# Recommendation model with two target-attention poolings: set-up, TensorE's counts and tail rebuilt

**Trace summary.** How to read it: one execution, slowest core, us unless ns; L and a number is a source line. 1 busy time by engine, 2 the same in 40 slices (tenths; PEclk the granted TensorE clock), 3 DMA queues, 4 the chain that set the end, 5 groups by cost and what they waited for, 6 DMA issues and landing times.

```text
span 397.3 us, 21360 instructions
## 1 busy us (share of the span) xinstructions
PE 333.7 (84%) x9058; PEld 206.6 (52%) x9058; DVE 251.2 (63%) x1213; ACT 173.5 (44%) x281; POOL 189.3 (48%) x210
## 2 busy tenths in 40 slices
PE   3404749797989989999999999999999999999753
PEld 2402425353655556555656656666665665666422
DVE  2791134364768767767767777777777777777350
ACT  1401314343545545545545555555555554555201
POOL 2690334443545575555555556556555543333300
PEclk9999978898999999999999999999999999999865
DMA  5114796486496796796696797797787777770000
GB/s 160 40 20 130 241 303 212 117 241 207 113 285 176 226 291 191 216 281 204 202 295 195 219 282 207 216 285 213 222 262 228 230 233 229 231 216 7 2 2 1
DMA packets 51393, 75.76 MB, mean 191 GB/s; under 512 B 36380, under 2 KB 38816, under 8 KB 51360
## 3 DMA queue, kind: packets, MB, share of 16 engines
q1 hardware_dynamic: 50096, 74.90, 63.8%
q10 hardware_dynamic: 1264, 0.48, 0.6%
HBM read 67.13 MB, written 2.24 MB: 175 GB/s over the span
## 4 chain that ended last, share of the span: by engine, by line
PE 67%; SPq 13%; DMA 8%; issue 5%; POOL 3%; DVE 2%; ACT 1%; ACTq 0%; POOLq 0%; DVEq 0%
PE x L692 13%; PE x L666 10%; PE x L713 10%; PE sc L728 9%; PE x L683 8%; SPq L251 6%; PE sc L722 4%; PE x L676 4%; PE x L659 3%; DMA cb<-bias_parts 3%; PE x L704 2%; SPq L241 2%; DMA X<-in_tokens_t 2%; PE x L753 2%; SPq L244 1%
## 5 line engine op out<-in xcount | busy, mean ns | idle before, releaser
L613 POOL TENSOR_TENSOR Hm<-H,M 128x800 f32<-128x800 f32 x64 | 110.4, 1725 | 168.1 <-issue 120.3
L383 ACT ACTIVATE G<-x 128x800 f32<-128x800 f32 x128 | 107.3, 838 | 156.2 <-PE x L666 147.4
L528 DVE CUSTOM_DVE_ANT_0 junk<-sc,X 128x200 f32<-128x200 f32 x512 | 151.6, 362 | 24.2 <-PE sc L728 24.2
L520 DVE SCALAR_TENSOR_TENSOR H<-x,ratio,G 128x400 f32<-128x400 f32 x128 | 75.3, 630 | 100.3 <-ACT G L391 100.3
L692 PE MATMUL x<-X,W 64*32 64x200 f32 x2048 | 79.6, 353 | 9.9 <-issue 5.2
L692 PEld LDWEIGHTS x<-X,W 64*32 64x32 f32 x2048 | 44.9, 143 | 53.4 <-issue 49.9
L391 ACT ACTIVATE G<-x 128x400 f32<-128x400 f32 x128 | 57.5, 501 | 30.5 <-PE x L713 30.5
L713 PE MATMUL x<-G,BD 64*32 64x400 f32 x1024 | 62.4, 505 | 2.3 <-issue 2.3
L666 PE MATMUL x<-X,W 64*32 64x200 f32 x2048 | 61.4, 342 | 3.0 <-issue 3.0
L683 PE MATMUL x<-X,W 64*64 64x200 f32 x1024 | 56.2, 336 | 0.5 <-issue 0.5
L728 PE MATMUL sc<-Hm,W3s 32*64 32x400 f32 x1024 | 56.3, 505 | 0.0
(11 more groups left out here) (93 smaller groups left out, 149.5 us busy)
## 6 DMA issues: line engine op xcount, KB each, us to landing
X<-in_tokens_t SPq DMA_DIRECT2D x64, 800.0 KB, 5.5
M<-mask_rows SPq DMA_DIRECT2D x32, 400.0 KB, 4.5
W<-Wc SPq DMA_DIRECT2D x160, 36.0 KB
mask_rows<-Mc SPq DMA_DIRECT2D x2, 700.0 KB
cb<-bias_parts SPq DMA_DIRECT2D x42, 9.0 KB
cb<-bias_parts SPq DMA_DIRECT2D x42, 4.5 KB
bias_parts<-C3a SPq DMA_DIRECT2D x2, 192.0 KB, 2.5
big<-in_cbig ACTq DMA_DIRECT2D x1, 333.5 KB, 3.0
```

Of the source, the lines that this page charges most:

```text
L383: nc.scalar.activation(G1[:, s % 2, a].rearrange("p (n m) -> p n m", n=2), x1[:, :, 0:W2C], ACT.Silu).then_inc(silu1_done, 1)
L520: nc.vector.scalar_tensor_tensor(out=H2[:, t % 2, half], in0=x2[:, b, 0:W2C], scalar=ratio[:, A_2:A_2 + 1], in1=G2[:, t % 2, half], op0=AL ...
L528: last = nc.vector.tensor_tensor_reduce(out=junk[:, u], in0=sc[:, 2 * c + a, b * L:b * L + L], in1=X[:, t % RX, u * L:u * L + L], scale=1. ...
L613: nc.gpsimd.tensor_tensor(Hm[:, t % 2], H2[:, t % 2], M2[:, t // TM % RM, t % TM], ALU.mult).then_inc(hm_done, 1)
```

**Old kernel.**

| | before |
|---|---|
| median of 3 runs | 397.69 us (396.12 to 399.14) |
| the profiled execution, its own time | 399.09 us |
| its span | 397.3 us |
| TensorE matmul busy | 333.7 us (84%) |
| VectorE busy | 251.2 us (63%) |
| GpSimd busy | 189.3 us (48%) |
| ScalarE busy | 173.5 us (44%) |
| granted TensorE clock, mean | 0.956 |

**Reference program.**

```python
def din_attention(target, seq, length, p):          # seq: 2048 x 200 x 16
    t = broadcast(target)
    inp = concatenate([t, seq, t - seq, t * seq])   # 64 values a token
    h = dice(inp @ aW1 + ab1, aal1)                 # 16
    h = dice(h @ aW2 + ab2, aal2)                   # 8
    score = where(position < length, h @ aW3 + ab3, 0)
    return einsum('bl,bld->bd', score, seq)

pool1, pool2 = din_attention(target1, seq1, ...), din_attention(target2, seq2, ...)
emb = concatenate([user, pool1, target1, pool2, target2])
y = sigmoid(dice(dice(emb @ mW1 + mb1) @ mW2 + mb2) @ mW3 + mb3)
```

**Change tried.** The three-part split of the second layer's bias moves from GpSimd to VectorE, and the first layer's is interleaved with it. Tile 0's first-layer parts are copied from SBUF to SBUF as well as stored. The masks are made by 32 tensor-scalar instructions instead of four tensor-tensor ones, eight of them early. Three loads of X are issued at the start; the queue's order of weights, masks, X and biases is new; parameters of the head are loaded at slots 10 to 39 instead of 4 to 15. TensorE fetches registers for counts ahead, waits for the next tile's loads before a score, and its head is reordered: each layer for both blocks before the next, the last pooled term by itself, and the blocks in separate PSUM regions. The output is stored from two queues.

```diff
@@ set-up, SyncE
+            for c in range(2):
+                sp.dma_start(lens2[c:P:2], ...).then_inc(lens_in, 16)
             sp.wait_ge(big_in, 16)
             sp.wait_ge(k8_in, 16)
-            load_x(0)
-            sp.wait_ge(c3a_ready, PARTS)
+            for t in range(3):
+                load_x(t)
+            sp.wait_ge(zeroed, 3)
+            sp.wait_ge(c3a_ready, 1)
+            for r in range(2):
+                sp.dma_start(cb1[64 * r:64 * r + 2 * PARTS, 0, 0], C3a[0:2, r]).then_inc(cb_first, 16)
             for c in range(2):
                 sp.dma_start(bias1_dram[c]..., C3a[c:P:2]...).then_inc(bias1_stored, 16)
-            sp.wait_ge(c3b_ready, PARTS)
+            sp.wait_ge(c3b_ready, 1)
             sp.dma_start(bias2_dram..., C3b[:]...).then_inc(bias2_stored, 16)
-            sp.wait_ge(zeroed, 3)
-            sp.wait_ge(bias_stored, 48)
-            for part in range(2):
-                load_biases(0, part)
-            load_x(1)
-            sp.wait_ge(mask_ready, 4)
+            sp.wait_ge(bias1_stored, 32)
+            for r in range(2):
+                sp.dma_start(cb1[64 * r:64 * r + 2 * PARTS, 0, 1:TC], bias1_dram[:, r, :, 1:TC]).then_inc(cb_second, 16)
+            sp.wait_ge(bias2_stored, 16)
+            load_biases(0, 1)
+            sp.wait_ge(mask_ready, 1)
             for c in range(2):
                 sp.dma_start(mask_dram[c]...[0:8], Mc[c:16:2]...).then_inc(mask_stored, 16)
-            for half in range(2):
-                spread_weights(1, half)
+            spread_weights(1, 0)
             sp.wait_ge(mask_stored, 32)
-            load_masks(0)
-            load_x(2)
+            for group in range(2):
+                load_masks(group)
+            for t in range(3, 5):
+                load_x(t)
+            spread_weights(1, 1)
+            for part in range(2):
+                load_biases(1, part)
             for c in range(2):
                 sp.dma_start(mask_dram[c]...[8:], Mc[16 + c:P:2]...).then_inc(mask_stored, 16)
-            for part in range(2):
-                load_biases(1, part)
...
-                if s == 4:
-                    late_parameters()
-                if 8 <= s < 16:
-                    load_users(s - 8)
+                if 10 <= s < 19:
+                    late_parameters(s - 10)
+                if 24 <= s < 40:
+                    load_users(s - 24)
@@ ScalarE
-            act.wait_ge(c_done, 1)
-            for b in range(2):
-                nc.scalar.activation(Cf2[:, b], x2..., ACT.Identity).then_inc(c2_evac, 1)
-            for t in range(TW):
+            def first_weights(t):
                 act.wait_ge(wc_ready, t + 1)
...
+            for t in range(2):
+                first_weights(t)
...
+                    if s == 0 and a == 0:
+                        first_weights(2)
@@ VectorE: early, ahead of c1_done, then the parts
+            def masks(lo, hi):
+                for v in range(lo, hi):
+                    for g in range(4):
+                        for r in range(2):
+                            last = nc.vector.tensor_scalar(Mc[:, v // 2, g, v % 2, r * L:r * L + L], iota[:],
+                                                           lensf[:, v, 4 * r + g:4 * r + g + 1], None, ALU.is_lt)
+                return last
...
+            dve.wait_ge(lensf_ready, 1)
+            masks(0, 1)
...
+            dve.wait_ge(c_done, 1)
+            for b in range(2):
+                ins = nc.vector.tensor_tensor(Cf2[:, b]..., x2[:, b, 0:P]..., cadd..., ALU.add)
+                ins.then_inc(c2_evac, 1)
+            dve.wait_ge(c2_evac, 2)
...
+            for b in range(2):
+                ins = nc.vector.tensor_tensor(of_c2(2)[:, b], rest[:, b], of_c2(1)[:, b], ALU.subtract)
+            ins.then_inc(c3b_ready, 1)
...
-            for a in range(2):
-                for b in range(2):
-                    nc.vector.tensor_tensor(Mc[:, a, :, b, :]..., big[:, C_IOTA:C_IOTA + L]...,
-                        lensf[:, 2 * a + b, :]..., ALU.is_lt).then_inc(mask_ready, 1)
+            masks(1, 4).then_inc(mask_ready, 1)
@@ GpSimd
-            pool.wait_ge(c2_evac, 2)
-            nc.gpsimd.tensor_tensor(Cf2..., Cf2..., cadd..., ALU.add).then_inc(pool_chain, 1)
-            for part in range(PARTS):
-                ...
-                nc.gpsimd.tensor_copy(C3b[:, :, :, part], flat).then_inc(c3b_ready, 1)
-                ...
@@ TensorE
-                    counts[per_turn, known] = pe.alloc_register(f"count_{per_turn}_{known}")
-                    pe.reg_mov(counts[per_turn, known], turn * per_turn + known)
-                return pe.snap(counts[per_turn, known])
+                    counts[per_turn, known] = turn * per_turn + known
+                    pe.to_reg(counts[per_turn, known])
+                return counts[per_turn, known]
...
+            def wait_for_loads(s, turn=None):
+                ...
+                pe.wait_ge(x_in[s % RX], tokens)
+                if s >= TW and s % TW == 0:
+                    pe.wait_ge(w_in[s // TW % RW], spread)
+                if s < 2:
+                    pe.wait_ge([cb_first, cb_second][s], 32)
+                elif s % TC == 0:
+                    pe.wait_ge(cb_in[s // TC % RC], biases)
...
                     layer2(t)
+                    count(2 * s + 1, turn, 12), count(s - 2, turn, 6), count(s - 1, turn, 6)
...
                     layer1_wide(s, 1)
-                if s == NT:
-                    ...
-                    head1(0)
+                    if TW <= s + 1 < NT:
+                        wait_for_loads(s + 1, turn)
...
                     score(t)
+                    if turn is not None and s + 1 < TW + TURN:
+                        count(2 * s, turn, 12), count(2 * s + 2, turn, 12), count(s + 1, turn, 6)
+                if s == NT:
+                    ...
+                    head1(0, [None, 0, 1, 2, 3, 4]).then_inc(hid1_done, 1)
+                    pe.wait_ge(h2_done, 2 * NT)
+                    head1(1, [None, 0, 1, 2, 4])
...
-            pe.wait_ge(h2_done, 2 * NT)
-            head2(0)
             pe.wait_ge(ttr_done, NT)
-            head1(1)
-            head3(0)
-            head2(1)
-            pe.wait_ge(ytanh, 1)
-            head3(1)
+            head1(1, [3]).then_inc(hid1_done, 1)
+            for n in range(2):
+                head2(n)
+            for n in range(2):
+                head3(n)
```

More of the change, by code:

```diff
@@ L131, in build @@
         lensf = sb("lensf", [P, 4, NG])
+        iota = sb("iota", [P, L], BF16)
         tT = sb("tT", [P, NT * NU])
@@ L202, in build @@
         m_in = [sem(f"m_in{k}") for k in range(RM)]
-        bias_stored, mask_stored, y_stored = sem("bias_stored"), sem("mask_stored"), sem("y_stored")
-        dve_chain, pool_chain = sem("dve_chain"), sem("pool_chain")
+        bias1_stored, bias2_stored, mask_stored, y_stored = (
+            sem(n) for n in ("bias1_stored", "bias2_stored", "mask_stored", "y_stored"))
+        cb_first, cb_second, lensf_ready = sem("cb_first"), sem("cb_second"), sem("lensf_ready")
+        dve_chain = sem("dve_chain")
         dall_ready, t_done, ts_ready, small_done, dj_ready, bdc_ready, c_done = (
@@ L224, in loads_of_weights, with loads_of_biases, store_rows @@
             return group // RW + (group % RW > 0)
-        hid1 = x1[:, :, 0:256]
-        hid2 = x2[:, 0, 0:256]
-        hid3 = x2[0:NG, 1, 0:256]
-        block = ctx.enter_context(nc.Block())
+        def loads_of_biases(group):
+            return 64 * (group // RC + 1) - (32 if group % RC == 0 else 0)
+        hid1 = [x1[:, :, 0:HCOLS[1]], x2[:, :, 0:HCOLS[2] - HCOLS[1]]]
+        hid2 = [sc[:, n, 0:HCOLS[n + 1] - HCOLS[n]] for n in range(2)]
+        hid3 = [sc[0:NG, 2 + n, 0:HCOLS[n + 1] - HCOLS[n]] for n in range(2)]
+        block = ctx.enter_context(nc.Block())
+        def store_rows(queue, n, j):
+            lo, hi = T_HEAD[n] // 2, T_HEAD[n + 1] // 2
+            for z in range(2):
+                row = 2 * j + z
+                queue.dma_start(y_out[row:row + 1, 32 * lo:32 * hi].rearrange("o (t q u) -> (o q) t u", q=4, u=NU),
+                                yo[j:NG:2, z, lo:hi, :]).then_inc(y_stored, 16)
         @block.sync
@@ L260, in load_users @@
             def load_users(n):
[L261 to L272, removed]
+                q, j, tp = n // 4, n // 2 % 2, n % 2
@@ new lines, in load_users, with late_parameters @@
+                at = 64 * j + 16 * tp
+                sp.dma_start(UT[32 * q + 16 * j:32 * q + 16 * j + 16, tp],
+                             heads[at:at + 16, 0:512].rearrange("p (t c) -> p t c", c=32)[:, :, 8 * q:8 * q + 8]
+                             ).then_inc(users_in, 16)
+            def late_parameters(n):
+                if n == 0:
+                    sp.dma_start(w32[:],
+                                 params[0:32, K_W32:K_W32 + MH2 + 2].unsqueeze(0).to_broadcast([4, 32, MH2 + 2])
+                                 ).then_inc(w32_in, 16)
+                elif n <= 5:
```

(201 more changed lines are left out.)

38 lines of the change are left out of this document (7 added, 31 removed).

**Outcome.** New time over old: 1.0219, so slower.

The changed kernel took 406.85 us (median of 4 runs, 403.46 to 410.53) against 396.9 us (4 runs) before: ratio 1.0219, 95% interval 1.0127 to 1.0311. It is slower, by 1.3 to 3.1%. (The ratio rests on the fast runs alone, without the one of 410.53 us.) The profiled execution took 407.22 us, its span is 405.4 us.

A forecast was written before the change was run, and what follows sets the result against it. TensorE was taken to set the time once it may run, so the change acts at the two ends. From 397.7 us, 17 (start), 6 (tail) and 1 (counts and earlier waits) were subtracted: about 374 us, range 367 to 384 us.

The forecast's parts named there:

- Counts: In the loop: counts, taken together with earlier waits, were put at a gain of 1 us.
- the wait for loads ahead of a score: In the loop: TensorE's wait for the next tile's loads, moved ahead of each score, was counted as nothing.
- Start: Before tile 3: bias splitting on VectorE starts tile 0 near 19 us and tile 3 at 41 us, not 58.20.
- the term of 17 us: At the start: tile 3 was to begin 17 us earlier, at 41 us instead of 58.20 us.
- Most of the early gain is kept: After tile 3: nothing is lighter or heavier than before, so most of the 17 us was to remain.
- Tail: At the end: head matmuls, one of two serial gate passes and half the store issues leave the chain, 6 us.
- The 3.74 us of head matmuls ahead of a score: At the end: these matmuls before a score were to leave the chain, as part of the 6 us.
- The output's stores: After the last output at 392.30 us: half of the store issues were to leave the chain, within the 6 us.
- The way to the other side: Crowded loads keep tile 3 near 58 us, the moved wait costs 0.1 us a tile: about 399 us.

**Why the prediction was wrong.**

The prediction was 374 us, faster; the kernel took 406.85 us against 396.9 us before.

The main cause is the wait for the next tile's loads, which the change put ahead of the score. With that wait alone put back to the head of layer 1 the changed kernel took 371.37 us: the early wait costs 35.5 us (the two were measured in separate sets of runs, in which the kernel before took 396.9 and 398.36 us). Put alone into the old kernel it took the time from 398.36 to 421.49 us.

The step that failed: "Counts and earlier waits in the loop I count as 1 us, the wait for loads ahead of a score as nothing." The prediction gave no reason for the nothing. The old kernel's loop waited only 4.4 us for these loads, but that small figure meant that they came just in time: with the wait alone moved, the same kernel waited 28.7 us for them. The score and the first layer-2 part that used to run ahead of the wait take some 1.5 us (a score starts at 278.69 us, the next tile's layer 1 at 280.14 us), and the last biases of a group of three tiles landed 0.3 to 3.3 us after TensorE had reached the new place: 31.5 us in 18 waits, where the old place, in the changed kernel, waits 7.4 us in 9. And the order closes a loop: the score feeds the pooling, the pooling frees the X buffer, and the loads waited for stand in one in-order queue with the X load that waits for that buffer. After one hold of 2.88 us the DMA engines' share fell to 0.12 for 3 us. The hold need not cost this: with the awaited weights and biases issued ahead of the mask and X loads, and the wait left where the change put it, the kernel took 368.7 us.

Point by point:

- Start. Tile 0 was placed near 19 us and started at 16.60. Tile 3 was placed at 41 us, 17 us earlier than before; it started at 49.05 us, because tile 0's score was held 8.83 us for tile 3's weights. Without that hold it started at 42.65 us. So the term of 17 us was 9.15 us with the early wait, which also acts here, on top of the loop, and 15.6 us without it.
- "Most of the early gain is kept, because nothing after tile 3 is lighter or heavier than before." TensorE's work was indeed the same (295.17 against 294.42 us busy); its idle time in the loop was not (39.6 against 15.2 us). Equal work is no argument for equal time where a wait has moved.
- Tail. Counted as 6 us, measured as 7.9 us (29.46 to 21.55 us): the size was a little low, and the mechanism was right in part. The head's matmuls behind the last pooling did leave the chain, but for 0.64 us of 2.27, and from that pooling to the last output it is 5.0 us instead of 8.1. The 3.74 us of head matmuls ahead of a score did not leave it: 3.1 us of head matmuls (at 388.40 and 390.86 us) now stand right ahead of the last score. What changed is that they run while the score before is pooled, a pooling that TensorE used to wait for, as in the timeline of TensorE, kernel before, 363 to 398 us:

```profile
379.80 0.56 PE L722 MATMUL sc<-M,b3s 32*64 32x400 bf16 x8 [2.56 <-DVE pooled L528]
```

- The output's stores, of whose issues half were to leave the chain, gave none of the tail's gain: from the last output to the end it is 5.0 us in both (392.30 to 397.3, 400.40 to 405.4).
- Counts. Put, with the earlier waits, at 1 us. The old kernel's loop shows 1.5 us in 9 short gaps ahead of layer 1, one a turn, and the changed kernel's loop none; the old kernel with only the wait moved shows none there either, so it is not shown that the counts removed them.
- The way to the other side, a time of about 399 us, was named with the right suspect and the wrong size: 0.1 us a tile for the early wait, and only along with a late tile 3. It was 25.2 us over 61 tiles, 0.41 us a tile, with tile 3 in fact 9 us earlier. (Its own terms, 397.7 - 6 + 61 x 0.1, give 398 us.)

The sum without the wait, 397.7 - 17 - 6 - 1 = 374 us, lies close to the 371.37 us that the change takes with the wait at its old place, in part because its errors cancel: there the start gave 15.6 us and not 17, the tail 7.9 us and not 6. The change without the early wait stands 25.5 us under the 396.9 us of before; one moved wait took all of that and 10 us more.

The gap at the loop's entry is older than the change: TensorE stood idle 5.17 us there before and 5.59 us after, with nothing to wait for in the trace. The Trainium skill (Runtime: NRT & Kernel Launch, section Instruction fetch mechanics) says that a taken branch outside the fetched window forces a fetch "before execution can continue". The traces agree for the first pass only: the gap recurs at the entry in every kernel here, 5.2 to 6.2 us, and one of the two queues for instructions moved two packets between 40.5 and 50 us in the changed kernel. At the nine later turns the same engine stood idle 0.17 us each before and not at all after, and from 90 to 380 us that queue moved no packets. What the 5 us are is open; no run took the loop away.

**What to carry to other kernels.**

Before moving a wait ahead of work, ask what that work releases: if its result frees a buffer whose refill stands in the same in-order queue as the awaited loads, the moved wait holds up its own supply. A wait that costs nothing where it stands may only be just in time; compare the landing times of its loads with the new place, not the old wait with zero. And in one in-order queue the loads with the nearest deadline belong ahead of a load that waits for a buffer.

**What the runs showed of the hardware.**

- A small load can take several microseconds: two biases, 4.5 KB each, took 3.65 us from the end of their issue to the release of TensorE in a turn with an X load issued between the two halves of the group (DMA share 0.74 in that stretch), and at most 2.5 us in a turn of another kernel with none between (0.60). It is one turn each, and the cause of the difference was not isolated.
- A hold of 2.88 us in TensorE was followed by a stretch of 3 us at a granted clock of 0.57 and one at 0.86, although TensorE was busy all through both. Over the whole loop it shows little (0.97 against 0.98), and the busy time is the same, so most of the loss shows as idle time.
- The idle stretches of TensorE that no wait explains lie at the loop's entry and in its first turn (in the changed kernel 5.59 us at the entry and four more, of 0.73 to 1.96 us, up to 84.3 us); from there to the end of the loop there is none.
